# A VectorE turn of the attention context, paired row maxima and longer three-way splits on GpSimd

### What does this kernel compute?

```python
def _mha(q, k, v, wq, wk, wv, wo):
    B, S, d = q.shape
    dh = d // H
    qh = (q @ wq).reshape(B, S, H, dh)
    kh = (k @ wk).reshape(B, S, H, dh)
    vh = (v @ wv).reshape(B, S, H, dh)
    scores = jnp.einsum('bqhd,bkhd->bhqk', qh, kh) / jnp.sqrt(jnp.asarray(dh, q.dtype))
    attn = jax.nn.softmax(scores, axis=-1)
    ctx = jnp.einsum('bhqk,bkhd->bqhd', attn, vh).reshape(B, S, d)
    return ctx @ wo
...
for c in range(NUM_NOD):
...
    q = ew[c, 0] * (nodes[in_q] @ We[eq] + be[eq])
    k = ew[c, 1] * (nodes[in_k] @ We[ek] + be[ek])
    v = ew[c, 2] * (nodes[in_v] @ We[ev] + be[ev])
    o = _mha(q, k, v, Wq[c], Wk[c], Wv[c], Wo[c])
    nodes[c] = act_w[c] * o + q
```

### Which lines change?

TensorE no longer turns the context: VectorE transposes bank_c in squares of 32, divides, and transposes back. The bias of the values is folded through the output weights in the preparation and added with the residual, which moves to the next step. All 16 value matmuls of a unit (two passes each in the trace) stand in one stretch in h = 2, instead of half of a unit in h = 2 and half in h = 6; the probabilities have a ring of 12 heads. Row maxima are taken for two heads in one instruction, where their banks are neighbours. ScalarE copies the values and evicts queries and keys as fp32; all three parts are then made on GpSimd with four operations instead of two. `pe_step` keeps the places of the remaining calls, and `pool_step` is unchanged: maxima, keys, queries. The core of the diff:

```diff
-        probs = sb("probs", [P, HEADS, TILES * SEQ])
-        neg_max = [sb(f"neg_max{i}", [P, HEADS * TILES]) for i in range(2)]
+        probs = sb("probs", [P, RING, TILES * SEQ])
...
-        bank_a = [ps(f"bank_a{i}", [P, 512]) for i in range(2)]
+        bank_a = ps("bank_a", [P, A_BANKS, TILES, SEQ])
...
-        bank_j = [ps(f"bank_j{i}", [P, 512]) for i in range(3)]
-
-
-        JOBS = {"q": 0, "k": 0, "m": M_LAG, "v": V_LAG, "t1": E_LAG, "qh": 0, "t2": E_LAG, "o": E_LAG}
+        bank_j = [ps(f"bank_j{i}", [P, 512]) for i in range(J_BANKS)]
+
+
+        JOBS = {"q": 0, "k": 0, "m": M_LAG, "v": V_LAG, "qh": 0, "o": E_LAG}
...
+            if n >= A_BANKS:
+                pe.wait_ge(a_drained, (n - A_BANKS) // 2 + 1)
+            head = HEAD[h]
...
+                ins = nc.tensor.matmul(bank_a[:, n % A_BANKS, t, :], q_[0:STACK, head, t * P:(t + 1) * P],
+                                       k_[0:STACK, head, :], start=True, stop=True)
...
-        def pe_values(pe, u, half):
-            if half == 0 and u >= 1:
-                pe.wait_ge(ctx_drained, u)
+        def pe_values(pe, u):
+            if u >= 1:
+                pe.wait_ge(ctx_turned, u)
             pe.wait_ge(drained["v"], u + 1)
-            pe.wait_ge(exp_done, HEADS * u + HALF * (half + 1))
-            for t in range(TILES):
-                for j in range(HALF):
-                    h = HALF * half + j
-                    ins = nc.tensor.matmul(bank_c[32 * j:32 * j + 32, half * SEQ:(half + 1) * SEQ],
-                                           values[u % SLOTS][:, t, h, :], probs[:, h, t * SEQ:(t + 1) * SEQ],
-                                           start=(t == 0), stop=(t == TILES - 1), skip_group_check=True)
+            pe.wait_ge(exp_done, HEADS * (u + 1))
+            for half in range(2):
+                for t in range(TILES):
+                    for j in range(HALF):
+                        h = HALF * half + j
+                        ins = nc.tensor.matmul(bank_c[32 * j:32 * j + 32, half * SEQ:(half + 1) * SEQ],
+                                               values[u % SLOTS][:, t, HEAD[h], :],
+                                               probs[:, (HEADS * u + h) % RING, t * SEQ:(t + 1) * SEQ],
+                                               start=(t == 0), stop=(t == TILES - 1), skip_group_check=True)
             ins.then_inc(pv_done, 1)
...
-        def pe_context(pe, job, s):
+        def pe_output(pe, s):
             u = s - E_LAG
-            bank_free(pe, job, s)
-            b = bank_of(job, u)
-            if job == "t1":
-                pe.wait_ge(ctx_drained, u + 1)
-                for t in range(TILES):
-                    for half in range(2):
-                        n = 2 * t + half
-                        ins = nc.tensor.transpose(b[:, n * P:(n + 1) * P], ctx_t[:, half, t * P:(t + 1) * P], ident[:, :])
-            elif job == "t2":
-                pe.wait_ge(drained["t1"], u + 1)
-                for t in range(TILES):
-                    ins = nc.tensor.transpose(b[:, t * P:(t + 1) * P], ctx_n[:, t].rearrange("p h e -> p (h e)"), ident[:, :])
-            else:
-                pe.wait_ge(drained["t2"], u + 1)
-                ins = nc.tensor.matmul(b[:, 0:SEQ], w_o[:, u // BATCH, :], ctx_nt[:, :], start=True, stop=True)
-            ins.then_inc(written[job], 1)
+            bank_free(pe, "o", s)
+            pe.wait_ge(ctx_ready, u + 1)
+            nc.tensor.matmul(bank_of("o", u)[:, 0:SEQ], w_o[:, u // BATCH, :], ctx_nt[:, :], start=True, stop=True).then_inc(written["o"], 1)
...
                     if exists(m):
                         pe_shift_rows(pe, s)
                     if exists(e):
-                        pe_values(pe, e, 1)
+                        pe_values(pe, e)
                 if h == 3 and exists(w):
                     pe_projection(pe, "v", s)
-                if h == 4 and exists(e):
-                    pe_context(pe, "t1", s)
                 if h == 5 and exists(p):
                     pe_projection(pe, "qh", s)
-                if h == 6:
-                    if exists(e):
-                        pe_context(pe, "t2", s)
-                    if exists(b):
-                        pe_values(pe, b, 0)
                 if h == 7 and exists(e):
-                    pe_context(pe, "o", s)
+                    pe_output(pe, s)
 
 
 
         def act_exp(act, u, h):
             act.wait_ge(b_written, HEADS * u + h + 1)
+            n = HEADS * u + h
+            if n >= RING:
+                act.wait_ge(pv_done, (n - RING) // HEADS + 1)
+            nc.scalar.activation(probs[:, n % RING, :], bank_b[h % 2][:, :], ACT.Exp).then_inc(exp_done, 1)
...
+        def act_evict(act, job, u):
+            act.wait_ge(written[job], u + 1)
             if u >= 1:
-                act.wait_ge(pv_done, 2 * u + h // HALF - 1)
-            nc.scalar.activation(probs[:, h, :], bank_b[h % 2][:, :], ACT.Exp).then_inc(exp_done, 1)
-
-        def act_hi(act, job, u):
-            act.wait_ge(written[job], u + 1)
-            if u >= 2:
-                saved_wait(act, job, u - 2)
-            src = bank_of(job, u)[:, 0:SEQ]
-            dst = parts[job][u % 2][:, 0, :]
+                act.wait_ge(lo_ready[job], u)
+            src, dst = bank_of(job, u)[:, 0:SEQ], rest[job][:, :]
             if job == "k":
                 ins = nc.scalar.activation(dst, src, ACT.Identity, bias=b_k[:, u // BATCH:u // BATCH + 1])
             else:
                 ins = nc.scalar.activation(dst, src, ACT.Copy)
-            ins.then_inc(hi_ready[job], 1)
+            ins.then_inc(drained[job], 1)
+
+        def act_values(act, u):
+            act.wait_ge(written["v"], u + 1)
+            if u >= SLOTS:
+                act.wait_ge(pv_done, u - SLOTS + 1)
+            nc.scalar.copy(values[u % SLOTS][:, :, :, 0:DH], bank_of("v", u)[:, 0:SEQ].rearrange("p (t h e) -> p t h e", t=TILES, h=HEADS)
+                           ).then_inc(drained["v"], 1)
...
-                    act_hi(act, "k", p)
+                    act_evict(act, "k", p)
                 if h == 2 and exists(m):
                     act_shift_rows(act, m)
                 if h == 3 and exists(m):
                     send_shift_rows(act, m)
+                if h == 4 and exists(w):
+                    act_values(act, w)
                 if h == 5 and exists(p):
-                    act_hi(act, "qh", p)
+                    act_evict(act, "qh", p)
...
         def dve_max(dve, u, h):
-            dve.wait_ge(a_written, HEADS * u + h + 1)
+
+            n = HEADS * u + h
+            dve.wait_ge(a_written, n + 2)
             if h == 0 and u >= 2:
                 dve.wait_ge(max_ready, u - 1)
...
+            first, head = n % A_BANKS, HEAD[h]
+            if first + 1 < A_BANKS:
+                groups = [(bank_a[:, first:first + 2], neg_max[u % 2][:, head:head + 3:2, :])]
+            else:
+                groups = [(bank_a[:, (n + i) % A_BANKS], neg_max[u % 2][:, HEAD[h + i], :]) for i in range(2)]
+            for src, dst in groups:
+                ins = nc.vector.tensor_reduce(dst, src, axis=AX.X, op=ALU.max, negate=True)
+            ins.then_inc(a_drained, 1)
+
+        def dve_turn(dve, u):
+            dve.wait_ge(pv_done, u + 1)
+            nc.vector.transpose(ctx_q[:, :, :, :].rearrange("p a n c -> p (a n c)"), bank_c[:, :]).then_inc(ctx_turned, 1)
+
+        def dve_reciprocals(dve, u):
+            dve.wait_ge(ctx_turned, u + 1)
+            nc.vector.reciprocal(recip[:, :, :, :], ctx_q[:, :, :, DH:DH + 1]).then_inc(recip_ready, 1)
+
+        def dve_normalize(dve, u):
+            dve.wait_ge(recip_ready, u + 1)
+            nc.vector.tensor_tensor(ctx_n[:, :, :, :].rearrange("p n a e -> p a n e"), ctx_q[:, :, :, 0:DH],
+                                    recip[:, :, :, :].to_broadcast([P, 2, SQUARES, DH]), ALU.mult).then_inc(normed, 1)
+
+        def dve_turn_back(dve, u):
+            dve.wait_ge(normed, u + 1)
             if u >= 1:
-                dve.wait_ge(lo_ready[job], u)
-            src = bank_of(job, u)[:, 0:SEQ]
-            dst, hi = rest[job][:, :], parts[job][u % 2][:, 0, :]
-            if job == "k":
-                ins = nc.vector.scalar_tensor_tensor(out=dst, in0=src, scalar=b_k[:, u // BATCH:u // BATCH + 1], in1=hi,
-                                                     op0=ALU.add, op1=ALU.subtract)
-            else:
-                ins = nc.vector.tensor_tensor(dst, src, hi, ALU.subtract)
-            ins.then_inc(drained[job], 1)
+                dve.wait_ge(written["o"], u)
+            nc.vector.transpose(ctx_nt[:, :], ctx_n[:, :, :, :].rearrange("p n a e -> p (n a e)")).then_inc(ctx_ready, 1)
+
+        def dve_residual(dve, u):
+            dve.wait_ge(written["o"], u + 1)
+            n = u // BATCH
+            nc.vector.scalar_tensor_tensor(out=at(n, u), in0=bank_of("o", u)[:, 0:SEQ], scalar=b_o[:, n:n + 1], in1=at(n, u),
```

(155 more changed lines are left out.)

21 lines of the change are left out of this document (1 added, 20 removed).

### What does the profiler show before the change?

One profiled execution on the slowest core, in us unless ns is written; L12 is line 12 of the kernel. 1 busy time (PEld: TensorE's weight loads), 2 busy tenths in 40 slices (PEclk: granted clock), 3 DMA queues, 4 the chain that ended last, 5 costly groups with the idle time before them and its releaser, 6 DMA issues.

```text
span 1026.7 us, 25244 instructions
## 1 busy us (share of the span) xinstructions
PE 939.0 (91%) x8241; PEld 646.2 (63%) x8241; DVE 829.0 (81%) x1963; ACT 711.7 (69%) x1566; POOL 424.8 (41%) x829
## 2 busy tenths in 40 slices
PE   5798579999999999999999999999999999999930
PEld 2344447777777777777777777777777777776520
DVE  6997378888888888888888888888888888888576
ACT  4265447777777777777777777777777777777755
POOL 7360244444444444444444444444444444443145
PEclk9898699999999999999999999999999999999975
DMA  7000398777777777777777777777777777776002
GB/s 210 17 0 1 81 291 223 215 207 216 213 211 212 213 219 216 208 215 214 212 211 212 217 207 215 214 212 212 211 217 217 212 207 209 223 213 191 3 1 82
DMA packets 226062, 186.89 MB, mean 182 GB/s; under 512 B 18298, under 2 KB 204302, under 8 KB 225934
## 3 DMA queue, kind: packets, MB, share of 16 engines
q1 hardware_dynamic: 221038, 184.10, 63.2%
q10 hardware_dynamic: 4896, 1.18, 0.5%
HBM read 93.87 MB, written 90.18 MB: 179 GB/s over the span
## 4 chain that ended last, share of the span: by engine, by line
PE 81%; DVE 3%; ACT 2%; POOL 1%; DMA 1%; issue 1%; SPq 0%; ACTq 0%; POOLq 0%
PE bank_c L702 19%; PE bank_a L678 18%; PE bank_b L690 16%; PE bank_j L655 4%; PE bank_j L723 4%; PE bank_j L657 4%; PE bank_j L665 4%; PE bank_j L660 4%; PE bank_j L730 4%; PE bank_j L727 2%; PE bank_j L711 2%; ACT node L187 1%; DVE neg_max L830 1%; POOL nb_inv L172 1%; DMA qs<-max_rows 0%
## 5 line engine op out<-in xcount | busy, mean ns | idle before, releaser
L830 DVE TENSOR_REDUCE neg_max<-bank_a 128x2 f32<-128x512 f32 x768 | 524.0, 685 | 88.7 <-PE bank_a L678 82.2
L770 ACT ACTIVATE probs<-bank_b 128x512 f32<-128x512 f32 x768 | 457.5, 597 | 170.2 <-PE bank_b L690 169.1
L678 PE MATMUL bank_a<-ks,qs 112*128 112x256 bf16 x1536 | 296.7, 274 | 8.0 <-DMA qs<-parts_scratch 4.2
L690 PE MATMUL bank_b<-qs,ks 115*128 115x256 bf16 x1536 | 293.3, 272 | 2.0 <-DMA qs<-max_rows 1.0
L678 PEld LDWEIGHTS bank_a<-ks,qs 112*128 112x128 bf16 x1536 | 133.2, 98 | 147.0 <-DVE neg_max L830 44.8
L702 PE MATMUL bank_c<-probs,values 128*32 128x256 f32 x3072 | 205.6, 385 | 0.3 <-ACT probs L770 0.3
L889 POOL TENSOR_TENSOR q_parts<-q_rest,zeros 128x256 bf16<-128x256 f32 x96 | 70.0, 729 | 250.2 <-DVE q_rest L844 250.2
L690 PEld LDWEIGHTS bank_b<-qs,ks 115*128 115x128 bf16 x1536 | 148.4, 97 | 25.6 <-ACT probs L770 3.3
L889 POOL TENSOR_TENSOR k_parts<-k_rest,zeros 128x256 bf16<-128x256 f32 x96 | 69.9, 728 | 200.7 <-DVE k_rest L841 200.7
L702 PEld LDWEIGHTS bank_c<-probs,values 128*32 128x32 f32 x3072 | 80.2, 109 | 56.5 <-issue 17.2
L841 DVE SCALAR_TENSOR_TENSOR k_rest<-bank_j,b_k,k_parts 128x256 f32<-128x256 f32 x96 | 46.5, 484 | 58.8 <-ACT k_parts L779 58.8
(11 more groups left out here) (140 smaller groups left out, 1104.7 us busy)
## 6 DMA issues: line engine op xcount, KB each, us to landing
ks<-parts_scratch SPq DMA_DIRECT2D x96, 448.0 KB, 3.8
qs<-parts_scratch SPq DMA_DIRECT2D x96, 448.0 KB, 3.8
parts_scratch<-k_parts SPq DMA_DIRECT2D x192, 192.0 KB, 2.6
parts_scratch<-q_parts SPq DMA_DIRECT2D x192, 192.0 KB, 2.5
parts_scratch<-k_parts SPq DMA_DIRECT2D x96, 64.0 KB, 2.1
parts_scratch<-q_parts SPq DMA_DIRECT2D x96, 64.0 KB, 2.5
x<-in_L_attn_u SPq DMA_DIRECT2D x8, 256.0 KB, 5.8
out<-node SPq DMA_DIRECT2D x8, 256.0 KB, 2.4
```

The source lines that it names most:

```text
L678: ins = nc.tensor.matmul(bank_a[h % 2][:, t * SEQ:(t + 1) * SEQ], q_[0:STACK, h, t * P:(t + 1) * P], k_[0:STACK, h, :], start=True, stop=True)
L690: ins = nc.tensor.matmul(bank_b[h % 2][:, t * SEQ:(t + 1) * SEQ], k_[:, h, t * P:(t + 1) * P], q_[:, h, :], start=True, stop=True)
L770: nc.scalar.activation(probs[:, h, :], bank_b[h % 2][:, :], ACT.Exp).then_inc(exp_done, 1)
L830: nc.vector.tensor_reduce(neg_max[u % 2][:, h * TILES:(h + 1) * TILES], bank_a[h % 2][:, :].rearrange("p (t k) -> p t k", t=TILES), axis=A ...
```

### What were the times without the change?

| what | value |
|---|---|
| time, median of 3 runs | 1028.12 us (1027.92 to 1028.68) |
| profiled execution: its time, its span | 1028.5 us, 1026.7 us |
| busy share of the span: PE, DVE, ACT, POOL | 91%, 81%, 69%, 41% |
| 200 to 980 us: busy PE, DVE, ACT, POOL of 780 us | 776.52, 643.69, 581.19, 316.83 us; granted PE clock 1.00 |
| one step (starts of POOL L889 q_parts at 501.04 and 509.78) | 8.74 us |
| DVE L844, q_rest from bank_j and the high part | 0.42 us each |
| DVE L830, one maximum of 128x512 | 685 ns each, 8 a unit |
| PE L723, 4 turns of ctx_t, to the next score matmul (507.30 to 507.73) | 0.43 us |
| ACT L770, one exponential; next evictions (504.02, 504.51, 504.89) | 0.49 and 0.38 us from start to start |

### What was expected?

A loop through GpSimd bounds the step: 3.86, 1.55, 3.04, 1.12 and 0.15 make 9.7 us, 9.3 if the copy hides, taken as 9.55. That adds 75 us over 92 units, less some 4: 1098 us, range 1060 to 1132.

### Did it help?

New time over old: 1.101, so slower.

The changed kernel takes 1133.06 us (four runs, 1128.46 to 1134.09) against 1028.34 us before: 1.101 times as long, 95% interval 1.0979 to 1.1041, or 104.7 us more. The forecast side is right, and the time lies 1 us above the range.

The account below looks back on a forecast made before the run.

Parts of the forecast that it names:

- The forecast side: Whole kernel: slower than before, chance 0.87, against 0.11 for faster and 0.02 for within 0.2%.
- the loop through GpSimd's longer split: TensorE's turned maxima to scaled queries, GpSimd's splits, next turn: said to set the step, taken as 9.55 us.
- loses work too: VectorE: said only to lose work like TensorE, with no size given.
- From the turn to the queries: TensorE, turned maxima to scaled queries: 3.39 us before; values add 0.9, first turns leave with 0.43, giving 3.86.
- From there to GpSimd: Queries on TensorE to their split on GpSimd: 1.60 us before, about 1.55 after.
- the copy of the values: ScalarE, ahead of the queries on the way to GpSimd: adds 0.3 to 0.4 us unless it hides.
- The split with four operations: GpSimd's split of the queries: 0.81, 0.75, 0.81 and 0.67 us, about 3.04 us.
- the maxima 1.10 against 1.12: GpSimd's split of the maxima, which the next turn on TensorE needs: 1.12 us, as before.
- that case, 9.7: GpSimd loop with ScalarE's copy of the values not hidden: 9.7 us a step, against 9.3 if it hides.
- The other side: Maxima split in time, so only TensorE's sum counts: near 945 us; faster had chance 0.11.
- merging the stretches: TensorE's values in one stretch: said to save some 0.25 us a step if only TensorE's sum counts.

### Why was the prediction right in its side and wrong in its loop?

**What came true.** The prediction said that TensorE, though relieved of work, would lose more to a loop that closes within one step and has the merged values in it. The kernel became slower, 1133.06 us against 1028.34 before and a forecast of 1098. The main cause of the measured outcome is the merged stretch of value matmuls on TensorE: with the values in two stretches again, and nothing else undone, the kernel took 1050.92 us. So 82 of the 104.7 us come from one stretch of 1.86 us in place of one of 1.00 us, standing where VectorE and, through the queries, GpSimd wait for what comes behind it.

**The step that failed.** The prediction took the loop through GpSimd's longer split for the one that sets the step: "TensorE would wait over a microsecond a step for GpSimd". TensorE waits 1.37 us a step, but for VectorE (84.3 us from 300 to 900 us), and not for GpSimd. The prediction passed over VectorE with the words that it "loses work too", and gave its path no term. VectorE does lose work (82.5% of the time busy before, 643.69 of 780 us; 72.5% after, 579.87 of 800 us), but it was also given the whole path of the context, and in an order that stops it. A maximum of heads 2 and 3 needs the scores of head 3, which stand behind the values, so VectorE is idle for 2.2 us during the stretch and then owes TensorE everything at once: two paired maxima, the turn, the reciprocals, the division, the turn back. This ring measures 9.77 us in the trace, against a step of 8.74 us before. The forecast of 9.55 us a step was a sum for another loop. That it came near is in part luck: the loop that was added up is only 0.27 us shorter than the one that binds, and the merged stretch stands in both.

**The terms of the predicted loop.** That loop runs from TensorE's turn of the split maxima over the values to its projection of the scaled queries, on to GpSimd, through GpSimd's splits of the queries and of the maxima, and back to the next turn. From the turn to the queries the changed kernel took 4.19 us (499.87 to 504.06) against a forecast of 3.86: TensorE waits for a maximum on the way, which the sum left out. From there to GpSimd it took 1.15 against 1.55, since the copy of the values hides here. The split with four operations took 3.05 against 3.04, and the maxima 1.10 against 1.12. So the two misses nearly cancel, and that loop was ready 0.27 us before TensorE needed it. It bound only where VectorE's was shortened: with the values one head later the kernel took 1119.05 us and TensorE waited 0.67 us a step for GpSimd. There the copy does not hide, and the step of 9.69 us is the prediction's own sum for that case, 9.7. With that loop cut as well, by splitting the queries one step later, the kernel took 1073.19 us.

**What nobody had in the sum.** VectorE's division reads two tiles of SBUF. In the changed kernel it takes 738 ns on average, while GpSimd works through its longer split. With the queries split one step later, GpSimd stands still at that moment, the division takes 410 ns, and the kernel took 1107.96 us, 25 less. With only the values one head later, and GpSimd's order as it was, the division starts ahead of GpSimd's operation and takes 415 ns. The Trainium skill, "SBUF — State Buffer", section "SBUF: two separate sides", says that VectorE and GpSimd share one pair of ports under an exclusive lock, which a VectorE instruction with two SBUF inputs takes against a GpSimd one that reads SBUF; the trace agrees with its words "the other fully blocks" as far as VectorE goes: the slow division starts at 505.52, when GpSimd is in an operation on two SBUF tiles that ends at 505.94, and ends at 506.22. All 62 divisions from 300 to 900 us start under such an operation, with 0.41 to 0.60 us of it to come, and end 0.27 to 0.29 us behind its end. Of GpSimd it shows less: the operation behind such a division took 731 ns, against 670 where the division came earlier, and one that started 0.28 to 0.36 us into a short division took its usual 726. That the overlap is what makes the division long is therefore shown; that the lock is the reason for it is the page's account, which no run here tests apart.

**The other side.** Should the maxima be split in time, so that TensorE does not wait, the prediction had 945 us. Its term of some 0.25 us a step for merging the stretches measures 0.14 us: 1.86 us in place of twice 1.00. No run came near 945 us: with both loops shortened, the kernel still took 1073.19 us, with TensorE waiting 0.53 us a step for VectorE (18.9 + 16.2 us in 66 steps). What the remaining 22 us of the kernel with two stretches are made of was not taken apart. Its chain of waits still runs through VectorE in the same order, and its division again starts under GpSimd's operation and takes 747 ns, some 0.33 us a step more than with GpSimd still; whether the 22 us go with that was not tested.

The granted clock of TensorE was 1.00 from 200 to 980 us before and from 200 to 1000 us after, so the clock has no part in the difference of the steps.

### What carries over to other kernels?

Where engines run fixed lists in order, write down for each of them the ring through one step: which of its results the pacing engine waits for, and which of the pacing engine's results it needs first. A longer stretch on the pacing engine lengthens every ring that contains it, even if its own sum falls; a fall in the sum of an engine says nothing about its ring. Leave a long stretch in parts (1050.92 us here), or put it where the other engines have complete work to do meanwhile (behind the second head of a pair, not between the two: 1119.05 us, and 1073.19 with the other ring cut too), and look for the second longest ring before paying for the first.

### What did the runs show of the hardware that was not expected?

- A VectorE multiplication of two SBUF tiles (128x256, fp32) took 410 to 415 ns on average where no GpSimd operation was under way at its start or less than 0.11 us of one was left, and 738 to 747 ns where it started under one with 0.41 us or more left; there it ended 0.27 to 0.29 us behind that operation, in all 129 cases from 300 to 900 us. The turn of the same size from SBUF, with one input, took 445 ns in either case.
- VectorE's turn of 128x512 fp32 in squares, out of PSUM, took 705 ns, about as much as a maximum over the same elements (672 ns).
- In the first kernel with the queries split a step later (1213.93 us), in which transfers set the step, TensorE was busy for 1.28 of the 2.80 us from 507.9 to 510.7 us, with waits for VectorE and then for a transfer; the granted clock was 1.00. From 510.8 to 514.0 us TensorE was busy all the time and the granted clock was 0.53, near the lower of its two levels (1.2 of 2.4 GHz). A projection had 0.85 us of the chain there (511.65) instead of 0.43.
